# A value bias added in SBUF by GpSimd in place of TensorE's bias products

## The chip, the core and the metric

The kernel runs on one core of a Trainium2 chip. The metric is the device time of one launch in microseconds, median of several runs; lower is better.

## The reference

One layer of a transformer-like network on x of 1 x 256 channels x 96 x 96 pixels, all in f32. Cut to what matters here:

```python
def conv(fuse, Wq, bq, Wk, bk, Wv, bv):      # fuse = x normalised over the channels
    # filters of |fuse|, a query product, a maximum: they give mask
    fuse_Value = einsum('oc,bchw->bohw', Wv, fuse) + bv[None, :, None, None]
    return fuse_Value + fuse_Value * mask
x = x + conv(_ln_c(x), ...)
t = tokens(x)                                # 9216 tokens of 256
t = t + ffn(_ln_t(t), ...)                   # the 4607 tokens of highest weight go through 256 -> 1024 -> 256
```

The change is about `fuse_Value`: a product of every token with Wv (256 x 256), and bv added to each token.

## The kernel before

The pixels lie as 9216 tokens by 256 channels, in three thirds (b = 0 to 2) and six steps (k = 0 to 5). A (k, b) is 512 tokens: four tiles of 128 tokens on the partitions. All of x1 stays in SBUF in `rows`, [128, third, tile, 260], with 256 channels and four more words. The engines are programmed by hand, each with its own order, and hand over by semaphores; loops over steps are hardware loops (`Fori`).

Stage 1 does the following for each (k, b):
- VectorE takes statistics of the four tiles (L742) of step k + 1, turns the twelve tiles of a step into means and variances (`moments`, L693 to L701), and after ScalarE's square root (L516) into scale and shift (`rstd`, L707 to L715, and L748).
- ScalarE normalises x into `v_tok` (L525, four instructions).
- TensorE transposes the four tiles to channels on partitions (L1183, eight instructions, `transpose1`).
- ScalarE copies them from PSUM to `v_st` (`hold_v`, L537), and for b = 0 also their absolute values to `vabs` (L536).
- VectorE makes the absolute values for b = 1 and 2 (the sign operation, L754), and reduces `v_st` to the largest and least magnitude (`extremes`, L756 and L758).
- TensorE makes the value product (`value`, by `product`): for each of the four tiles first the bias product at L1167, whose weights are three rows of ones and which moves the bias, split into three bf16 parts on three partitions, and then two f32 products with Wv (L1171, each of which has two records). Two tiles go to one PSUM bank, banks 6 and 7.
- ScalarE puts the results into `rows` over x, two tiles at a time (`keep_value`, L542).

ScalarE's order is `hold_v` of the third before, `normalise` of this one, for b = 2 the square root of the next step, `keep_value` of the third two before. TensorE's is `transpose1` of the next third, `value` of this one. The value product waits for bank 6 or 7 of the third before to be emptied. VectorE's is, per step: statistics and moments of step k + 1, extremes of (k, 0), the wait for the square root, scale and shift, extremes of (k, 1) and of (k, 2). The value products of step 5 are made later, in stages 2 and 3.

The bias is split by GpSimd (`bias_split`, L432 to L439, a chain of small operations) at the start. VectorE waits for its end at L777 before `stage1(0)`, because the split uses parts of `vabs`, and TensorE waits at L1197 behind its first transposes. Otherwise GpSimd has nothing to do in stages 1 and 2. In stage 3 it adds squares (L452) and later issues DMAs.

Stage 2 rounds the absolute values to levels and takes a few of their Fourier coefficients. Stage 3 makes the query product, its maxima, the gate (`apply_gate`, L860, multiplies the values in `rows` in place), adds x by a DMA, and takes the second statistics. Stage 4 picks the tokens, stage 5 runs them through the two layers.

Of the kernel before, what the change touches and what calls it, by code (L numbers as in the profile page):

```python
# [25 lines left out]
P = 128  # L26
C = 256
HALVES = C // P
# [72 lines left out]
def layer_kernel(nc, x, wq, wv, bq, bv, wr, b2, br, w1, b1, w2, const_f, const_i, const_b, digits, fwd_basis,  # L101
# [16 lines left out]
    with ctx:  # L118
        def sb(name, shape, dt=f32, until=ctx):
            return until.enter_context(nc.sbuf_tensor(name, shape, dt))  # L120

        def sem(name):
            return ctx.enter_context(nc.semaphore(name))
# [7 lines left out]
        b2_s = sb("b2_s", [P, C])  # L131
        br_s = sb("br_s", [P, 1])
        b1_s = sb("b1_s", [P, HT])
        stats = sb("stats", [P, TPS, 6])
        mean = sb("mean_s", [P, TPS])[:, :]
        small = sb("small", [P, 14, TPS])
# [128 lines left out]
        bias_in = sem("bias_in")  # L265
        consts_in = sem("consts_in")
        bias_parts = sem("bias_parts")
        fwd_in = sem("fwd_in")
        x_in = [sem(f"x_in{b}") for b in range(THIRDS)]

# [8 lines left out]
        s1_abs = sem("s1_abs")  # L279
        s1_mm = sem("s1_mm")  # L280
        s1_ext = sem("s1_ext")

        s2_level = sem("s2_level")
        s2_q = sem("s2_q")
# [63 lines left out]
        def _(sp):  # L348
# [2 lines left out]
            sp.dma_start(cf[:, :], const_f).then_inc(first_in, 16)  # L351
            sp.dma_start(wv_s[:, :, :], wv.rearrange("(h p) n -> p h n", p=P)).then_inc(first_in, 16)
            sp.dma_start(bias_f[:, 0:C], bq).then_inc(bias_in, 16)
            sp.dma_start(bias_f[:, C:2 * C], bv).then_inc(bias_in, 16)
            sp.dma_start(cb[:, :], const_b).then_inc(first_in, 16)
            with sp.Fori(1, STEPS) as k:
                for b in range(THIRDS):
                    sp.wait_ge(x_in[b], 16 * k)
                    sp.dma_start(rows[:, b, bass.ds(TPC * k, TPC), 0:C],
                                 x_v[b, bass.ds(k, 1)].rearrange("k p (j n) -> p (k j) n", j=TPC)).then_inc(x_in[b], 16)  # L360
# [57 lines left out]
        def _(pool):  # L418
# [20 lines left out]
                pool.tensor_tensor(bias_s[:, :], part_b[0], part_b[2], ALU.add).then_inc(bias_parts, 1)  # L439

            bias_split()


            def add_x(k, b):
# [242 lines left out]
        def _(dve):  # L687
# [58 lines left out]
            def norm(k):  # L746
                rstd(k, s1_stats, N1, s1_sd, free=None if isinstance(k, int) and k == 0 else THIRDS * k)
                dve.scalar_tensor_tensor(small[:, 5, :], mean, -1.0, small[:, 4, :], ALU.mult, ALU.mult).then_inc(s1_norm, 1)  # L748

            def extremes(k, b):  # L750
                c = THIRDS * k + b
                dve.wait_ge(s1_vst, c + 1)
                if b > 0:
                    dve.tensor_single_scalar(vabs[:, b, bass.ds(k, 1), :].rearrange("p k n -> p (k n)").bitcast(i32), v_st[b].bitcast(i32),  # L754
                                             NO_SIGN, ALU.bitwise_and)
                dve.tensor_reduce(high_of[:, :, bass.ds(c, 1)], v_st[b].rearrange("p (h a n) -> p h a n", h=HALVES, a=1), AX.X, ALU.max,  # L756
                                  apply_absolute_value=True)
                dve.tensor_reduce(low_of[:, :, bass.ds(c, 1)], v_st[b].rearrange("p (h a n) -> p h a n", h=HALVES, a=1), AX.X, ALU.min,  # L758
                                  apply_absolute_value=True).then_inc(s1_mm, 1)
# [14 lines left out]
                statistics1(0, b)  # L774
            moments(0, EPS_C, s1_stats, N1)
            norm(0)
            dve.wait_ge(bias_parts, 8)  # L777
            stage1(0)
            with dve.Fori(1, STEPS - 1) as k:
                stage1(k)  # L780
            stage1(STEPS - 1, ahead=False)
# [74 lines left out]
            def apply_gate(k, b):  # L856
                if b == 0:
                    dve.wait_ge(s3_gate, k + 1)
                r = rows[:, b, bass.ds(TPC * k, TPC), 0:C].rearrange("p j (g m) -> p j g m", m=GROUPS)
                dve.tensor_tensor(r, r, gate_of_third(b), ALU.mult).then_inc(s3_gated, 1)  # L860

# [298 lines left out]
        def _(pe):  # L1160
            def product(k, b, lhs, banks, w, bias, ready, done, used):
                for jj in range(2):
                    for j in (2 * jj, 2 * jj + 1):
                        o = ps[:, banks[jj], (j % 2) * C:(j % 2 + 1) * C]
                        if j % 2 == 0:
                            used(jj)
                        pe.matmul(o, constb("ones")[0:3, :], bias, start=True, stop=False)  # L1167
                        for h in range(HALVES):
                            if jj == 0 and j == 0:
                                ready(h)  # L1170
                            ins = pe.matmul(o, lhs[:, h * CHUNK + j * P:h * CHUNK + (j + 1) * P], w[:, h, :], start=False, stop=h == HALVES - 1)  # L1171
                    ins.then_inc(done, 1)

            def later(k, b, n):
# [9 lines left out]
                ins.then_inc(s1_tr, 1)  # L1184

            def value(k, b):
                product(k, b, v_st[b], (6, 7), wv_s, bias_s[:, C:2 * C], lambda h: pe.wait_ge(s1_vst, THIRDS * k + b + 1), s1_val,
                        lambda jj: None if isinstance(k, int) and k == 0 and b == 0 else pe.wait_ge(s1_out, 2 * (THIRDS * k + b - 1) + jj + 1))

            def stage1(k):  # L1190
# [3 lines left out]

            pe.wait_ge(first_in, 16 * 3)
            transpose1(0, 0)
            pe.wait_ge(bias_parts, 8)  # L1197
            stage1(0)
            with pe.Fori(1, STEPS - 2) as k:
                stage1(k)  # L1200
            for b in range(2):
                transpose1(STEPS - 2, b + 1)
                value(STEPS - 2, b)
            transpose1(STEPS - 1, 0)
            transpose1(STEPS - 1, 1)
            value(STEPS - 2, 2)
# [268 lines left out]
```

## Time and profile before

| | us |
|---|---|
| median of 3 timed runs | 635.44 (634.11 to 635.88) |
| profiled execution, its time | 629.88 |
| profiled execution, its span | 628.2 |
| TensorE busy in the span | 487.5 (78%) |
| VectorE busy | 432.6 (69%) |
| ScalarE busy | 255.0 (41%) |
| GpSimd busy | 156.8 (25%) |
| 144 bias products of L1167, median of one | 0.278 |

Of the 144 bias products 60 are those of the value in steps 0 to 4. The profile names engines as PE (TensorE matmul), PEld (TensorE weight load, beside PE), DVE (VectorE), ACT (ScalarE), POOL (GpSimd) and SP (SyncE, which issues DMAs). In its 40 slices, of 15.7 us each, a digit is the busy share in tenths. PEclk is the TensorE clock granted, as a share of the full one. Records of matmuls overlap, so their durations don't add up to the time that they take; the chain of waits gives each its share.

### The profile page before, as it was taken

Reading aid. Unit: us, or ns where it says so; the run is one execution under the profiler, and the core shown is the slowest. Engines: PE = TensorE matmul, PEld = TensorE weight load, DVE = VectorE, ACT = ScalarE, POOL = GpSimd, SP = SyncE. Lnnn points to the kernel's source line nnn. Section 1 sums busy time; section 2 is a strip of 40 time slices with the busy share of each in tenths; the row PEclk is TensorE's granted clock in tenths of the full one; section 3 lists DMA queues with packets and bytes.
Section 4 is the critical chain, followed back from the end, with each engine's and each line's share of the span. In section 5 each row is a group of like instructions: output and inputs, shape, how many; then the busy total and the mean of one; then the engine's idle time right before and its main releaser. Section 6 shows DMA issues by size and latency. Waiting matters only on the chain.

```text
span 628.2 us, 8414 instructions
## 1 busy us (share of the span) xinstructions
PE 487.5 (78%) x2648; PEld 359.9 (57%) x2648; DVE 432.6 (69%) x1103; ACT 255.0 (41%) x401; POOL 156.8 (25%) x141
## 2 busy tenths in 40 slices
PE   0699999487999999999000025899999999999970
PEld 0466666365455554445000014689989989989970
DVE  4578776797214599999968894897776776776310
ACT  2477778465534456677233300342232232232100
POOL 3300000000315465445200003402352352252050
PEclk9999999789999999999655555799999999999995
DMA  9950000001104578899796201200120120120010
GB/s 288 286 189 0 0 0 1 0 1 51 34 17 74 111 135 236 240 212 285 208 284 260 107 1 33 69 0 19 51 68 20 48 69 26 44 68 25 9 59 9
DMA packets 33914, 57.15 MB, mean 91 GB/s; under 512 B 3670, under 2 KB 24284, under 8 KB 33756
## 3 DMA queue, kind: packets, MB, share of 16 engines
q1 hardware_dynamic: 20444, 37.80, 17.4%
q0 software_dynamic: 13440, 18.96, 15.0%
q8 instruction: 17, 0.28, 0.2%
q14 instruction: 13, 0.11, 0.0%
HBM read 33.00 MB, written 23.74 MB: 90 GB/s over the span
## 4 chain that ended last, share of the span: by engine, by line
PE 60%; DVE 22%; issue 6%; DMA 4%; POOL 3%; DVEq 2%; ACT 1%; SPq 0%; ACTq 0%; POOLq 0%
PE ps L1346 16%; PE ps L1332 16%; PE ps L1171 16%; PE ps L1167 3%; DVE stats L869 3%; DVE arena L892 3%; PE ps L1183 3%; DMA rows<-in_x 2%; DVE vabs L804 2%; DVE qmax L843 2%; PE ps L1300 2%; DVE rows L860 1%; PE ps L1313 1%; DVE arena L985 1%; DVE arena L988 1%
## 5 line engine op out<-in xcount | busy, mean ns | idle before, releaser
L452 POOL TENSOR_TENSOR arena<-arena 128x512 f32<-128x512 f32 x36 | 47.4, 1406 | 167.5 <-ACT arena L592 167.5
L658 ACT ACTIVATE act_out<-ps,b_s 128x512 f32<-128x512 f32 x72 | 49.4, 688 | 89.9 <-PE ps L1332 89.9
L1171 PE MATMUL ps<-wv_s,arena 128*128 128x256 f32 x288 | 84.2, 416 | 0.0
L1171 PE MATMUL ps<-wq_s,arena 128*128 128x256 f32 x288 | 82.1, 406 | 0.7 <-ACT arena L600 0.7
L475 POOL DMA_INDIRECT got<-token_table,idx_get x36 | 37.1, 1031 | 182.1 <-DVE res L1118 97.2
L1346 PE MATMUL ps<-w_hi,hid_hi 128*128 128x256 f32 x288 | 81.4, 283 | 0.0
L1346 PE MATMUL ps<-w_lo,hid_hi 128*128 128x256 f32 x288 | 80.8, 281 | 0.0
L1346 PE MATMUL ps<-w_hi,hid_lo 128*128 128x256 f32 x288 | 80.8, 281 | 0.0
L1332 PE MATMUL ps<-ln_hi,w_hi 128*128 128x512 f32 x144 | 57.8, 401 | 1.2 <-ACT ln_hi L664 0.8
L1171 PEld LDWEIGHTS ps<-wv_s,arena 128*128 128x128 f32 x288 | 50.3, 194 | 13.1 <-issue 0.7
L1332 PE MATMUL ps<-ln_lo,w_hi 128*128 128x512 f32 x144 | 57.6, 400 | 0.0
L1332 PE MATMUL ps<-ln_hi,w_lo 128*128 128x512 f32 x144 | 57.3, 398 | 0.0
L1171 PEld LDWEIGHTS ps<-wq_s,arena 128*128 128x128 f32 x288 | 48.5, 189 | 14.0 <-ACT arena L600 1.8
L1346 PEld LDWEIGHTS ps<-w_hi,hid_hi 128*128 128x128 f32 x288 | 54.5, 189 | 0.4
L1346 PEld LDWEIGHTS ps<-w_lo,hid_hi 128*128 128x128 f32 x288 | 54.4, 189 | 0.4
L1346 PEld LDWEIGHTS ps<-w_hi,hid_lo 128*128 128x128 f32 x288 | 54.4, 189 | 0.0
L843 DVE TENSOR_REDUCE qmax<-ps 128x16 f32<-128x512 f32 x36 | 23.9, 686 | 41.0 <-PE ps L1171 41.0
L1293 PE MATMUL ps<-arena,cb 128*128 128x7 bf16 (+2 forms) x14 | 2.6, 188 | 63.8 <-DVE arena L976 34.4
L1098 DVE TENSOR_TENSOR hid_lo<-act_out,hid_hi 128x512 fp32r<-128x512 f32 x72 | 49.8, 692 | 2.5
L481 POOL DMA_INDIRECT out_tokens<-res,idx_put x36 | 40.1, 1113 | 43.6 <-DVE idx_put L1104 17.3
L592 ACT ACTIVATE arena<-ps 128x1024 f32<-128x1024 f32 x36 | 34.8, 1017 | 28.3 <-PE ps L1255 28.3
L1096 DVE CAST hid_hi<-act_out 128x512 fp32r<-128x512 f32 x72 | 30.6, 425 | 20.3 <-ACT act_out L658 20.3
(166 smaller groups left out, 885.1 us busy)
## 6 DMA issues: line engine op xcount, KB each, us to landing
token_table<-rows SPq DMA_DIRECT2D x18, 520.0 KB, 3.9
rows<-in_x SPq DMA_DIRECT2D x18, 512.0 KB, 5.4
rows<-in_x POOLq DMA_DIRECT2D x18, 512.0 KB, 8.4
out_tokens<-vabs SPq DMA_DIRECT2D x18, 512.0 KB, 6.3
arena<-in_inv_basis SPq DMA_DIRECT2D x18, 256.0 KB, 2.9
w_raw<-in_w SPq DMA_DIRECT2D x2, 1024.0 KB, 6.2
arena<-in_fwd_basis SPq DMA_DIRECT2D x1, 1242.0 KB, 8.1
got<-token_table,idx_get POOLq DMA_INDIRECT x36, 2.9
```

The costliest lines, as they stand in the source:

```text
L452: pool.tensor_tensor(squares[h][:, 0, :], squares[h][:, 0, :], squares[h][:, 1, :], ALU.add).then_inc(s3_sum, 1)
L475: pool.indirect_dma_start(got[b][:, j, :], None, table[:, :], bass.IndirectOffsetOnAxis(idx_get[:, b, j:j + 1].bitcast(u32), 0)).then_inc( ...
L481: pool.indirect_dma_start(out[:, :], bass.IndirectOffsetOnAxis(idx_put[0:n, b, j:j + 1].bitcast(u32), 0), res[0:n, j, :], None).then_inc(s ...
L592: act.activation(squares[h].rearrange("p r n -> p (r n)"), ps[:, 2 * h:2 * h + 2, :].rearrange("p a n -> p (a n)"), ACT.Square).then_inc(s ...
L658: act.activation(act_out[:, t % 4, :], ps[:, 2 + t % 2, :], ACT.Gelu_apprx_tanh, bias=b1_s[:, t:t + 1]).then_inc(s5_gelu, 1)
L843: dve.tensor_reduce(qmax[:, 2 * jj:2 * jj + 2, :, b], ps[:, query_bank(b, jj), :].rearrange("p (j g m) -> p j m g", j=2, m=GROUPS), AX.X, ...
L869: ins = dve.bn_stats(stats[:, TPC * b + j, :], row(k, b, j)[:, 0:C])
L1096: dve.tensor_copy(hid_hi[b][:, t, :], act_out[:, t % 4, :]).then_inc(s5_hi, 1)
L1098: dve.tensor_tensor(hid_lo[b][:, t, :], act_out[:, t % 4, :], hid_hi[b][:, t, :].bitcast(f32), ALU.subtract).then_inc(s5_split, 1)
L1171: ins = pe.matmul(o, lhs[:, h * CHUNK + j * P:h * CHUNK + (j + 1) * P], w[:, h, :], start=False, stop=h == HALVES - 1)
L1332: ins = pe.matmul(o, w[:, h, ws], x[b][:, h, :], start=i == 0, stop=i == len(products) - 1)
L1346: ins = pe.matmul(o, x[b][:, t, js], w[:, t, :], start=t == 0 and x is hid_hi and w is w2_hi, stop=last)
```

## The change

GpSimd adds bv to the values of steps 0 to 4 in `rows`, in place, after ScalarE has put them there: one instruction of 128 x 1024 for each (k, b), 15 in all, with bv broadcast to 128 partitions (`bv_s`, loaded by one more DMA of 128 KB). The add for (k - 1, b) waits for a point in VectorE's work on (k, b): for b = 1 and 2 until its sign operation has ended, for b = 0 until moments of step k + 1 are done and `v_st` of (k, 0) is there. `product` leaves out the bias products where it is given no bias; the first f32 product then starts the sum. Step 5 keeps its bias products. VectorE's wait for the split goes behind `stage1(0)`, TensorE's ahead of the transposes of step 5. The gate of step 0 waits for all 15 adds.

```diff
@@ sync @@
-            sp.dma_start(bias_f[:, C:2 * C], bv).then_inc(bias_in, 16)
+            sp.dma_start(bias_f[:, C:2 * C], bv[0:3, :]).then_inc(bias_in, 16)
             sp.dma_start(cb[:, :], const_b).then_inc(first_in, 16)
+            sp.dma_start(bv_s[:, :], bv).then_inc(bv_in, 16)
@@ gpsimd @@
             bias_split()
+            def add_bias(k, b, ahead=True):
+                pool.wait_ge(s1_out, 2 * (THIRDS * (k - 1) + b + 1))
+                if b > 0:
+                    pool.wait_ge(s1_sign, (THIRDS - 1) * k + b)
+                else:
+                    pool.wait_ge(s1_vst, THIRDS * k + 1)
+                    if ahead:
+                        pool.wait_ge(s1_stats, N1 * (k + 1) + 4)
+                r = rows[:, b, bass.ds(TPC * (k - 1), TPC), 0:C]
+                pool.tensor_tensor(r, r, by_channel(bv_s[:, :], TPC), ALU.add).then_inc(s1_biased, 1)
+
+            pool.wait_ge(bv_in, 16)
+            with pool.Fori(1, STEPS - 1) as k:
+                for b in range(THIRDS):
+                    add_bias(k, b)
+            for b in range(THIRDS):
+                add_bias(STEPS - 1, b, ahead=False)
@@ vector, extremes @@
                     dve.tensor_single_scalar(vabs[:, b, bass.ds(k, 1), :].rearrange("p k n -> p (k n)").bitcast(i32), v_st[b].bitcast(i32),
-                                             NO_SIGN, ALU.bitwise_and)
+                                             NO_SIGN, ALU.bitwise_and).then_inc(s1_sign, 1)
@@ vector @@
             norm(0)
+            stage1(0)
             dve.wait_ge(bias_parts, 8)
-            stage1(0)
@@ vector, apply_gate @@
                     dve.wait_ge(s3_gate, k + 1)
+                    if isinstance(k, int) and k == 0:
+                        dve.wait_ge(s1_biased, THIRDS * (STEPS - 1))
@@ tensor, product @@
-                        pe.matmul(o, constb("ones")[0:3, :], bias, start=True, stop=False)
+                        if bias is not None:
+                            pe.matmul(o, constb("ones")[0:3, :], bias, start=True, stop=False)
                         for h in range(HALVES):
                             if jj == 0 and j == 0:
                                 ready(h)
-                            ins = pe.matmul(o, lhs[:, h * CHUNK + j * P:h * CHUNK + (j + 1) * P], w[:, h, :], start=False, stop=h == HALVES - 1)
+                            ins = pe.matmul(o, lhs[:, h * CHUNK + j * P:h * CHUNK + (j + 1) * P], w[:, h, :],
+                                            start=bias is None and h == 0, stop=h == HALVES - 1)
@@ tensor, value @@
-                product(k, b, v_st[b], (6, 7), wv_s, bias_s[:, C:2 * C], lambda h: pe.wait_ge(s1_vst, THIRDS * k + b + 1), s1_val,
+                bias = bias_s[:, C:2 * C] if isinstance(k, int) and k == STEPS - 1 else None
+                product(k, b, v_st[b], (6, 7), wv_s, bias, lambda h: pe.wait_ge(s1_vst, THIRDS * k + b + 1), s1_val,
@@ tensor @@
             transpose1(0, 0)
-            pe.wait_ge(bias_parts, 8)
             stage1(0)
             with pe.Fori(1, STEPS - 2) as k:
                 stage1(k)
             for b in range(2):
                 transpose1(STEPS - 2, b + 1)
                 value(STEPS - 2, b)
+            pe.wait_ge(bias_parts, 8)
             transpose1(STEPS - 1, 0)
```

## Rows read from the trace of the kernel before

**Rows 1.** The page's slices of the span: TensorE's busy tenths.
```profile
PE   0699999487999999999000025899999999999970
```

**Rows 2.** Busy time by stretches, one whole step of stage 1 (instructions in brackets).
```profile
core 0: us, PE busy (x) PEld busy (x) DVE busy (x) ACT busy (x) POOL busy (x), PEclk, DMA share, GB/s
57.04:74.92 17.88, 17.88 (x85) 12.03 (x85) 13.95 (x33) 13.19 (x24) 0.00 (x0) 1.00 0.00 0
```

**Rows 3.** The chain of waits, pieces of one third: start, length, what.
```profile
55.75 0.87 PE ps L1183 x8
56.62 0.21 PE ps L1167
56.83 1.06 PE ps L1171 x4
```

**Rows 4.** Who waited for whom, 57 to 75 us: total, times, longest.
```profile
DVE small L707 <- ACT small L516: 3.5, 1, 3.5
```

**Rows 5.** The chain of waits at the start of TensorE's work.
```profile
21.77 1.97 PE ps L1183 x8
23.74 0.32 PE ps L1167
24.06 2.00 PE ps L1171 x4
...
30.64 0.21 PE ps L1167
...
31.91 0.87 PE ps L1183 x8
```

**Rows 6.** Instructions by time, the start: start, length, engine, line, [idle before].
```profile
10.75 1.14 POOL L433 TENSOR_TENSOR vabs<-bias_f,vabs 3x512 f32<-3x512 f32 x1
...
11.23 0.69 DVE L709 TENSOR_TENSOR small<-small 128x12 f32<-128x12 f32 x1
...
18.88 2.06 ACT L525 ACTIVATE arena<-rows,small 128x256 f32<-128x256 f32 x4
...
21.75 4.01 DVE L742 BATCH_NORM_STATS2 stats<-rows 128x6 f32<-128x256 f32 x12 [8.92 <-POOL bias_s L439]
```

**Rows 7.** Instructions by time, the step from 56 us.
```profile
56.55 0.28 PE L1167 MATMUL ps<-bias_s,cb 3*128 3x256 bf16 x1
56.75 1.02 ACT L536 ACTIVATE vabs<-ps 128x1024 f32 x1 [0.24 <-PE ps L1183]
...
58.58 2.07 ACT L525 ACTIVATE arena<-rows,small 128x256 f32 x4
...
65.99 0.17 DVE L709 TENSOR_TENSOR small<-small 128x12 f32<-128x12 f32 x1
...
66.93 0.70 DVE L754 TENSOR_SCALAR vabs<-arena 128x1024 int32 x1
...
69.91 0.69 DVE L754 TENSOR_SCALAR vabs<-arena 128x1024 int32 x1
```

**Rows 8.** All instructions of one line: shortest, median, longest in ns, first and last start.
```profile
L452 POOL TENSOR_TENSOR arena<-arena x36: 1252/1262/1813, 162.3 to 290.8; 128x512 f32<-128x512 f32 x36
...
L756 DVE TENSOR_REDUCE high_of<-arena x18: 1211/1215/1221, 26.6 to 118.8; 128x1024 f32 x12, 128x2 f32<-128x1024 f32 x6
```

**Rows 9.** Instructions by time, stage 3: GpSimd's adds and VectorE's statistics.
```profile
252.69 2.48 POOL L452 TENSOR_TENSOR arena<-arena 128x512 f32<-128x512 f32 x2 [1.07 <-ACT arena L592]
...
253.84 1.39 DVE L869 BATCH_NORM_STATS2 stats<-rows 128x6 f32 x4
```

**Rows 10.** Instructions by time, the end of stage 1.
```profile
109.17 1.05 ACT L542 ACTIVATE rows<-ps 128x512 f32<-128x512 f32 x2
...
115.10 0.69 DVE L754 TENSOR_SCALAR vabs<-arena 128x1024 int32<-128x1024 int32 x1 [0.51 <-ACT arena L537]
...
116.84 1.21 DVE L758 TENSOR_REDUCE low_of<-arena 128x2 f32<-128x1024 f32 x1
118.16 0.69 DVE L754 TENSOR_SCALAR vabs<-arena 128x1024 int32<-128x1024 int32 x1
...
121.47 0.16 DVE L789 TENSOR_TENSOR fin<-fin 128x2 f32<-128x2 f32 x1
```

More of the change, by code:

```diff
@@ L133, in layer_kernel @@
         b1_s = sb("b1_s", [P, HT])
+        bv_s = sb("bv_s", [P, C])
         stats = sb("stats", [P, TPS, 6])
@@ L267, in layer_kernel @@
         bias_parts = sem("bias_parts")
+        bv_in = sem("bv_in")
         fwd_in = sem("fwd_in")
@@ L281, in layer_kernel @@
         s1_ext = sem("s1_ext")
+        s1_sign = sem("s1_sign")
+        s1_biased = sem("s1_biased")
         s2_level = sem("s2_level")
@@ L1454 @@
         "bq": _np.broadcast_to(a["L0_conv_bq"].reshape(1, C), (3, C)),
-        "bv": _np.broadcast_to(a["L0_conv_bv"].reshape(1, C), (3, C)),
+        "bv": _np.broadcast_to(a["L0_conv_bv"].reshape(1, C), (P, C)),
         "wr": _np.broadcast_to(a["L0_ffn_wr"].reshape(1, C), (P, C)),
```

## The prediction

> **What bounds the kernel now.** I read the page's slices first [rows 1]. TensorE is 90% busy or more in slices 2 to 6, the stretch from about 31 to 110 us, and that is stage 1, where the removed products run. So the question is whether TensorE sets the pace there or only waits in a busy-looking way. The table by stretches for one whole step of stage 1 answers it [rows 2]: in 17.88 us TensorE is busy for 17.88, VectorE for 13.95, ScalarE for 13.19 and GpSimd for nothing, at the full granted clock (2.4 GHz). The chain of waits says the same [rows 3]: it goes through TensorE alone, 0.87 us for the eight transposes of a third, then four times 0.21 us of bias product and 1.06 us of value product. That is 0.87 + 4 x 1.27 = 5.95 us a third and 17.9 us a step. What is next is read from the waits of that step [rows 4]: VectorE waits 3.5 us, for ScalarE's square root. VectorE's cycle is thus 17.88 - 3.5 = 14.4 us of work and hand-overs.
>
> Ahead of this stands the start. GpSimd splits the bias until shortly before 21.75 us, and both TensorE's second transposes and VectorE's statistics of step 1 wait for it [rows 5, 6]. After that TensorE runs at the lower of its two levels (1.2 GHz) until 30.6 us (a value group takes 2.00 us and not 1.06).
>
> **The removed products.** There are 15 thirds (steps 0 to 4) with four bias products each, 60 in all. Each is 0.21 us on the chain while TensorE is fast and 0.32 while it is slow [rows 3, 5]. Its record is 0.28 us long, but the records overlap, so I take the chain's share. What the next group's first product would cost without it is not in the trace. The bounds are 0.11 us saved (if half of the 0.21 comes back as the load of the next weights) and 0.28 (the whole record). I take 0.21, because the second f32 product of a group, which follows another f32 product, fits twice into the 1.06. A third then takes 5.95 - 0.85 = 5.1 us, and a step 15.3.
>
> **The start.** The wait for the split moves behind step 4 on TensorE and behind step 0 on VectorE. TensorE's next condition is ScalarE's normalised third (0,1), which ends at 18.88 + 2.06 = 20.94 us [rows 6]. So TensorE goes on at 20.98 instead of 21.77: 0.8 us, and not the 5 us that TensorE's own wait suggests. VectorE's 8.9 us of waiting vanish, but are covered by TensorE, as what VectorE does there is wanted later. Of the bias products of third (0,0) three cost 0.32 and one 0.21, 1.2 us. The low clock takes part of this back. It rose 8.8 us after TensorE had gone on. If it rises 8.8 us after 20.98, thus at 29.8, the third (0,0) ends thus: transposes to 22.95, three groups of 2.00 to 28.95, the rest at the new pace at about 30.4, against 31.9 before. That is 1.5 us. If it rises at the same time as before, it is 1.1 us, and with the whole 0.8 + 1.2 it is 2.0. I take 1.5.
>
> **The steady part.** Behind it stand 14 thirds without a bias product, of 0.85 us each. Twelve of them, (0,1) to (4,0), shorten the chain: 12 x 0.85 = 10.2 us. I check the two covers. VectorE needs 14.4 of the 15.3 us. ScalarE needs, per step, three times 1.0 (copy) + 2.07 (normalise) + 1.2 (two results, 1.05 when back to back), and once 1.0 more (the absolute values) and 0.2 for the root: 14.0 us [rows 7, 10]. Its tightest place is the third with the absolute values: copy, copy and normalise run from 0.2 to 4.1 us behind the start of a value product [rows 7], which now lasts 4.24 us. The next transposes want that result, so 0.1 us is left. If it is missed, it costs at most 0.1 to 0.2 us a step, up to 1 us in all; I take nothing.
>
> **The adds.** GpSimd gets 15 adds of 128x1024 f32. Its nearest row is the add of 128x512 f32 in stage 3: 1252 to 1813 ns, median 1262 [rows 8]; two in a row take 2.48 us [rows 9]. An add of twice the size is thus 2.5 us, with bounds 2.3 (if 0.2 of the 1.26 is a fixed part) and 3.6 (twice the slowest). Here the row shows 1.25 us per 512. The Trainium skill, GPSIMD Engine Reference, section "Performance versus the Vector engine", states 4497 ns for 2048 elements, which as an estimate gives 2.25 us per add, and would make each delay of a sign operation below 0.25 us smaller.
>
> Nobody waits for an add before the gate of step 0 in stage 3, far behind the last add (about 120 us), so the adds cost only what they take from VectorE. The trace shows that such a cost exists: beside GpSimd's work at the start a VectorE operation on 12 elements with two SBUF inputs takes 0.69 us, and ends when GpSimd's ends, where it takes 0.17 otherwise [rows 6, 7]. Statistics beside GpSimd's adds in stage 3, on the other hand, keep their 0.41 us: those of step k in stage 3 take 1.39 us for four and run through an add [rows 9]. The reductions are of that kind (one input, one element per cycle: 1.21 us for 1024), the sign operation is not (0.69 us for 1024, two a cycle) [rows 7, 8]. The Trainium skill, SBUF — State Buffer, section "Who interferes with whom", rules that a reduction never contends and that an instruction in a two-port mode is blocked wholly until GpSimd ends; by that rule the sum stands as it is and the slower rival below has no chance.
>
> Each add starts when the sign operation ends. From there the two reductions give cover until the next VectorE operation: 69.91 - 66.93 = 2.98 us less 0.70 of sign, 2.28 us, less 0.08 for the wake-up: 2.2 us [rows 7]. Third 0: the next is a wait for the root, free. Third 2: statistics follow, free. Third 1: the sign operation of third 2 follows, delayed by 2.5 - 2.2 = 0.3 us. VectorE's cycle becomes 14.7 us, below 15.3. So nothing is lost in steps 1 to 4.
>
> **The tail.** The last step has no cover by TensorE. What ends stage 1 is VectorE's extremes of (5,2), and ahead of them its extremes of (5,1), which start at 115.10 when ScalarE delivers [rows 10]. ScalarE gets there by work of its own without a gap: normalise twice, keep twice, hold, normalise, hold. TensorE's faster (4,1) and (4,2) can't move that, and VectorE goes from 115.10 to 118.05 and could start the last sign at 118.05 instead of 118.16. These two thirds give 0.1 us in place of 1.7. The add of (5,1) runs 115.9 to 118.4 and delays the last sign by 0.3 us. The add of (5,2) ends about when the first small operation with two inputs comes (121.47, 3.3 us after the sign's start), no more than 0.1 us. Together -0.2 us (0 to -1.5).
>
> **The small rest.** One more load of 128 KB stands behind the constants in SyncE's queue, ahead of the x of step 1; SyncE's issue takes some 0.4 us, and x of step 1 isn't wanted before TensorE has done step 0. Nothing. Stages 2 to 5 are the same instructions.
>
> **Sum.** 1.5 + 10.2 - 0.2 = 11.5 us. Against the profiled execution (629.88 us, span 628.2) this is 618.4; that execution lies 5.6 us below the median 635.44 of the timed runs, so the forecast is 635.44 - 11.5 = 623.9. Its own bounds: a start of 1.1 to 2.0, ScalarE's tight place up to -1, the tail 0 to -1.5: 623.2 to 626.1, and about 2 us more either way for where the median of a few runs falls.
>
> **Rivals.**
> - ScalarE becomes the bound, as its order (hold, normalise, keep) ties each product to the third before. If a third takes 5.4 us in place of 5.1, twelve thirds give 0.55 each: 1.5 + 6.6 - 0.2 = 7.9, 627.5. Against it: 14.0 of 15.3 us, and the one tight place. Chance 0.07.
> - VectorE becomes the bound, as the adds last 3.6 us. Then third 1 loses 1.4 us, third 0 loses 0.9 (the small operations behind the root have two inputs): 16.7 us a step, 1.4 x 4 lost, and in the tail 1.4 + 1.2. Gain 11.7 - 8.2 = 3.5: 632. For it speaks the slowest add; against it that most are at the minimum. It decides from adds of 3.1 us (2.2 of cover and 0.9 of slack). Chance 0.08.
> - The products cost less than their share of the chain (0.11 each): 13 thirds of 0.44, 5.7 and the start's 0.8, less 0.2: 629.1. Chance 0.05.
> - Slower: the reductions can't run beside GpSimd's reads after all, and VectorE and GpSimd take turns. No row shows a reduction from SBUF beside an add. A step is then 14.4 + 3 x 2.5 = 21.9 us on VectorE, 4.0 more than now, four times 16, in the tail 7.5, less the start's 1.5: +22, 657. It turns slower from 3.5 us blocked a step. Statistics that run through adds speak against it. Chance 0.05.
> - The change doesn't do what it says (the adds come late and the gate of stage 3 waits): the adds end near 120 us, the gate comes behind 175. Left out.
>
> **Chances.** The forecast 0.75 and the four rivals, in all 1. Within 0.3% (1.9 us, what a measurement of this kernel can tell from no change) falls part of the second rival and little else: 0.04. Slower 0.05, faster 0.91. The range 621.5 to 628.5 holds the forecast and the first rival, 0.82.
>
> **What the profile would show.** A stretch of one step in the middle should be 15.3 us, with TensorE busy throughout; the chain should have 0.87 and 4.24 per third. TensorE should go on at 20.98 and the clock rise near 29.8. GpSimd's adds should be 2.5 us, and the sign of third 2 should lie about 2.58 us behind the end of that of third 1 and not 2.28. VectorE's wait for the root should fall from 3.5 to about 0.6 us. The forecast is wrong if the wait of TensorE for ScalarE grows per third, if the reductions get longer than 1.22 us, or if an add is over 3.1 us.

## The result and the profile after

The changed kernel takes 614.30 us (median of 4 runs, 613.58 to 616.28), the kernel before 634.78 in the same comparison (631.52 to 635.88). The ratio is 0.9691 with a 95% interval of 0.9646 to 0.9735, a gain of 17 to 22 us. Compared a second time (`after_again` below), it gains 17.1 us. I had forecast 623.9 with a range of 621.5 to 628.5: the sign and the place were right, the size was not. All ratios compare fast executions; of the kernel `f32_bias`, met further down, only one of four was fast (759.08 us) and the profiled one was not, so it has no ratio.

The page of the changed kernel: VectorE's share has gone up from 69% to 71%, TensorE's down from 78% to 76%.

```profile
span 614.6 us, 8361 instructions
...
PE 464.7 (76%) x2577; PEld 358.5 (58%) x2588; DVE 435.0 (71%) x1103; ACT 254.1 (41%) x401; POOL 192.1 (31%) x156
...
PE   0699983879999999995000064999999999999960
...
DVE  6599998972043999999778866987667677667310
```

Slices are 15.4 us here. Counting from 0, TensorE had 9 in slices 2 to 6 [rows 1]; now slice 5 has 8 and slice 6 has 3, as stage 1 ends in it. Two whole steps of stage 1, as busy time by stretches (the columns are those of [rows 2]):

```profile
50.08:64.52 14.44, 13.73 (x76) 11.91 (x75) 14.01 (x34) 13.57 (x25) 7.10 (x4) 1.00 0.00 0
64.52:78.96 14.44, 13.73 (x75) 11.80 (x74) 14.01 (x33) 13.49 (x25) 7.09 (x4) 1.00 0.00 0
```

A step is 14.44 us in place of 17.88, and the engine with no room left is VectorE (14.01 busy, the rest hand-overs). In [rows 4] it waited 3.5 us for ScalarE's root. Now VectorE has no wait in the list for one of these steps, and TensorE waits:

```profile
PEld ps L1212 <- issue: 1.1, 1, 1.1
PE ps L1212 <- ACT arena L550: 0.7, 1, 0.7
```

The instructions of the step by time, to be held beside [rows 3] and [rows 7]. L1199 is the value product, L1212 the transposes, L779 the sign operation, L459 GpSimd's add:

```profile
57.83 3.62 PE L1199 MATMUL ps<-wv_s,arena 128*128 128x256 f32 x16
...
58.54 0.70 DVE L779 TENSOR_SCALAR vabs<-arena 128x1024 int32 x1
...
59.42 2.37 POOL L459 TENSOR_TENSOR rows<-rows,bv_s 128x1024 f32 x1 [1.81 <-DVE vabs L779]
...
61.28 1.04 PE L1212 MATMUL ps<-cf,arena 128*128 128x128 f32 x8
61.40 0.94 DVE L779 TENSOR_SCALAR vabs<-arena 128x1024 int32 x1
...
62.16 3.62 PE L1199 MATMUL ps<-wv_s,arena 128*128 128x256 f32 x16
```

The 16 records of a value product now take 3.62 us from the first start to the last end. From one value product to the next is 62.16 - 57.83 = 4.33 us, where it was 5.96. (The distance ahead of the third with the absolute values is 5.25 us, as TensorE waits there.) So a third has lost 1.63 us on TensorE, 0.41 for each bias product, and not the 0.85 (0.21 each) that I took from the chain. Three such thirds are 13.0 us, which is below VectorE's cycle.

All adds, and all sign operations (shortest, median, longest):

```profile
L459 POOL TENSOR_TENSOR rows<-rows,bv_s x15: 2343/2362/2382, 39.7 to 101.0; 128x1024 f32 x12, 128x1024 f32<-128x1024 f32 x3
...
L779 DVE TENSOR_SCALAR vabs<-arena x12: 684/696/945, 28.8 to 100.0; 128x1024 int32 x8, 128x1024 int32<-128x1024 int32 x4
```

An add is 2.36 us. The sign of third 2 (61.40) ends 0.25 us late, as the add of third 1 runs until 61.79.

The start, beside [rows 5] and [rows 6]:

```profile
10.78 1.14 POOL L438 TENSOR_TENSOR vabs<-bias_f,vabs 3x512 f32<-3x512 f32 x1
10.84 1.11 DVE L726 TENSOR_TENSOR small<-small 128x12 f32<-128x12 f32 x1
...
12.67 1.14 POOL L440 TENSOR_TENSOR vabs<-vabs 3x512 f32<-3x512 f32 x1
12.70 1.14 DVE L736 SCALAR_TENSOR_TENSOR small<-small 128x12 f32<-128x12 f32 x1
...
22.72 1.97 PE L1212 MATMUL ps<-cf,arena 128*128 128x128 f32 x8 [3.98 <-ACT arena L550]
24.48 4.81 PE L1199 MATMUL ps<-wv_s,arena 128*128 128x256 f32 x16
...
29.12 1.04 PE L1212 MATMUL ps<-cf,arena 128*128 128x128 f32 x8
```

Two small operations of VectorE stood a whole GpSimd operation each, and TensorE went on at 22.72 us, later than before. Its value product nevertheless ended at about 29.1, 2.8 us earlier than in [rows 5], as TensorE left its lower level some 4 us after it had gone on and not 8.8. At the lower level the 16 records would have taken about 7 us by estimate (0.43 us a record, from groups of four at that level); they took 4.81. The level is read from the lengths of records here: the granted clock of the profile reads 1.00 from 16 to 31 us in both kernels. But four value records took 2.08 us from 23.99 us in the kernel before, as they do in `f32_bias` where the granted clock reads 0.50, and 1.13 us later on.

The end of stage 1 (VectorE's reduction over all extremes) is at 121.15 us before and at 103.15 after, 18.0 us earlier. The two profiled spans differ by less, 13.6 us. Of the missing 4.4 us, 3.2 are seen at the start of stage 3, where TensorE's clock fell in this execution; the other 1.2 lie behind the router.

```profile
142.00:146.00 4.00, 3.21 (x11) 1.05 (x12) 0.06 (x1) 2.36 (x4) 1.72 (x2) 1.00 0.20 50
146.00:150.00 4.00, 4.00 (x10) 2.50 (x10) 0.00 (x0) 2.66 (x4) 2.35 (x3) 0.54 0.26 81
150.00:154.00 4.00, 4.00 (x11) 2.07 (x11) 0.00 (x0) 0.60 (x1) 0.90 (x1) 0.60 0.00 0
154.00:158.00 4.00, 4.00 (x17) 2.32 (x16) 0.69 (x1) 1.63 (x3) 0.00 (x0) 1.00 0.00 0
```

TensorE had been busy for 3.21 of the 4.00 us ahead of the fall. At a granted clock of 0.54 and 0.60 the first query maximum came 13.9 us behind the first squares, against 10.7 before. Whether this is the change's is taken up with the experiments.

### The profile page after: what moved, and what is told of

Same layout as the page of the kernel before. It is cut to its first block, busy times and chain, and to the rows that moved or that the text cites. A ratio compares the mean times of both kernels' runs of the same rounds, so it can differ in the third digit from the quotient of the medians.

```text
span 614.6 us, 8361 instructions
## 1 busy us (share of the span) xinstructions
PE 464.7 (76%) x2577; PEld 358.5 (58%) x2588; DVE 435.0 (71%) x1103; ACT 254.1 (41%) x401; POOL 192.1 (31%) x156
## 3 DMA queue, kind: packets, MB, share of 16 engines
q0 software_dynamic: 13440, 18.96, 15.4%
## 4 chain that ended last, share of the span: by engine, by line
PE 45%; DVE 27%; issue 10%; DMA 9%; ACT 3%; DVEq 2%; POOL 2%; SPq 0%; ACTq 0%; POOLq 0%
PE ps L1362 17%; PE ps L1376 15%; DMA rows<-in_x 7%; PE ps L1199 6%; DVE stats L896 3%; DVE arena L919 3%; DVE vabs L829 2%; DVE qmax L868 2%; DVE stats L767 2%; PE ps L1330 2%; ACT arena L550 2%; DVE rows L887 1%; POOL out_tokens L506 1%; PE ps L1343 1%; DVE arena L1012 1%
## 5 line engine op out<-in xcount | busy, mean ns | idle before, releaser
L1199 PE MATMUL ps<-wq_s,arena 128*128 128x256 f32 x288 | 82.1, 406 | 0.7 <-ACT arena L625 0.7
L1199 PE MATMUL ps<-wv_s,arena 128*128 128x256 f32 x288 | 71.9, 400 | 0.0
L1199 PEld LDWEIGHTS ps<-wv_s,arena 128*128 128x128 f32 x288 | 55.0, 199 | 8.4 <-issue 0.6
L1199 PEld LDWEIGHTS ps<-wq_s,arena 128*128 128x128 f32 x288 | 48.5, 189 | 14.1 <-ACT arena L625 1.8
L459 POOL TENSOR_TENSOR rows<-rows,bv_s 128x1024 f32 (+1 forms) x15 | 35.4, 2363 | 46.1 <-DVE small L726 32.3
```

The lines of the kernel that those rows point to most:

```text
L459: pool.tensor_tensor(r, r, by_channel(bv_s[:, :], TPC), ALU.add).then_inc(s1_biased, 1)
```

## The experiments

Medians and ratios, each against the kernel before on the same chip; "step" is the distance of VectorE's statistics in the middle of stage 1, "end" that of stage 1.

| kernel | us | ratio (95%) | step | end |
|---|---|---|---|---|
| before | 634.78 | 1 | 17.88 | 121.1 |
| changed | 614.30 | 0.9691 (0.9646 to 0.9735) | 14.44 | 103.2 |
| waits_only | 631.55 | 0.9995 (0.9966 to 1.0024) | 17.88 | 119.7 |
| no_bias | 612.37 | 0.9701 (0.9654 to 0.9748) | 14.18 | 101.3 |
| unordered | 624.44 | 0.9881 (0.9833 to 0.9928) | 16.35 | 113.7 |
| wide_bias | 619.61 | 0.9810 (0.9763 to 0.9856) | 16.07 | 112.8 |
| f32_bias | 798.59 (759.1 to 810.3) | none | 22.84 | 164.1 |
| rows64 | 629.96 | 0.9976 (0.9955 to 0.9997) | 17.90 | 120.3 |
| full_rows | 609.35 | 0.9635 (0.9593 to 0.9676) | 14.91 | 105.9 |
| full_rows_waits | 609.32 | 0.9629 (0.9585 to 0.9673) | 14.9 | 106.3 |
| after_full | 606.35 | 0.9598 (0.9552 to 0.9643) | 14.42 | 102.3 |
| after_again | 614.82 | 0.9729 (0.9686 to 0.9771) | 14.42 | 102.3 |
| best | 606.64 | 0.9603 (0.9563 to 0.9642) | 14.18 | 102.8 |

### What is the start worth?

waits_only, from the kernel before:

```diff
             norm(0)
-            dve.wait_ge(bias_parts, 8)
             stage1(0)
+            dve.wait_ge(bias_parts, 8)
@@ tensor, stage1 @@
                     transpose1(*later(k, b, 1))
+                    if isinstance(k, int) and k == 0 and b == 0:
+                        pe.wait_ge(bias_parts, 8)
                     value(k, b)
@@ tensor @@
             transpose1(0, 0)
-            pe.wait_ge(bias_parts, 8)
             stage1(0)
```

> The kernel before with only its two waits for the bias split moved: VectorE's behind step 0, TensorE's from ahead of the second transposes to ahead of the first value product. All bias products stay. My forecast's term for the start: TensorE goes on at about 21.0 us and the kernel is 0 to 1 us faster. Rival (the early rise of TensorE's clock in the changed kernel, at about 26 us and not 30.6, comes from the earlier start): the first value product ends 3 us sooner and the kernel is 3 us faster.

The time is the same within 0.3%. TensorE went on at 22.66 us, later than in the first profile before, and was at its higher level from the second group on, with all bias products in place. Stage 1 ended 1.4 us sooner than in that profile. So the early rise does not come from the bias products' absence. Nor does the late start of 22.7 us belong to the change: in wide_bias, whose start is that of the kernel before, the first transposes begin at 16.7 us as well, and in full_rows at 15.1. It depends on how VectorE's small operations meet GpSimd's split: two of them stand beside whole GpSimd additions in wide_bias too (1.04 and 1.15 us), in the kernel before none is longer than 0.69. The stretch at the start of stage 3 doesn't need the change either: from the first squares to the first query maximum it is 13.8 us in waits_only, where nothing near it is changed, 13.9 in the changed kernel, 10.7 in the kernel before and 10.8 in unordered, which has the change. The granted clock fell there, for 3 to 7 us, in nine of twelve profiles (f32_bias left aside), and not in those of the kernel before, unordered and wide_bias. What makes it fall, and in how many executions of each kernel, is not shown; 3 us is within the spread of the kernel before (628.5 to 635.9 us over all comparisons).

### Does VectorE set the pace, and what do the adds take from it?

no_bias, from the changed kernel; the value of steps 0 to 4 gets no bias:

```diff
-            pool.wait_ge(bv_in, 16)
-            with pool.Fori(1, STEPS - 1) as k:
-                for b in range(THIRDS):
-                    add_bias(k, b)
-            for b in range(THIRDS):
-                add_bias(STEPS - 1, b, ahead=False)
@@ vector, apply_gate @@
-                    if isinstance(k, int) and k == 0:
-                        dve.wait_ge(s1_biased, THIRDS * (STEPS - 1))
```

> The changed kernel without GpSimd's 15 adds: the value of steps 0 to 4 gets no bias at all, and all else is as in the changed kernel. Theory 1 (in the changed kernel VectorE sets the pace of stage 1, with 14.44 us a step, and the adds take from it only the delay of the sign operation of third 2): a step takes 14.2 us, the sign operation is back at 0.69 us, the time is 1 to 2 us below the changed kernel. Rival (the adds cost nothing, VectorE's own work is 14.44): a step stays 14.4 us and the time is the same. Rival (TensorE still sets the pace): TensorE has no idle time in a step.

VectorE by time:

```profile
60.24 0.68 DVE L771 TENSOR_SCALAR vabs<-arena 128x1024 int32 x1
60.84 1.22 DVE L773 TENSOR_REDUCE high_of<-arena 128x1024 f32 x1
61.97 1.21 DVE L775 TENSOR_REDUCE low_of<-arena 128x1024 f32 x1
63.09 4.00 DVE L759 BATCH_NORM_STATS2 stats<-rows 128x6 f32 x12
```

The step is 14.18 us, the sign operation back at 0.68. The adds cost 0.26 us a step, and VectorE's own 14.18 is the bound; it has no wait in the list here either. TensorE's wait for ScalarE (0.7 us a step) is there without adds too. The totals don't tell the two kernels apart (0.9701 and 0.9691), the trace does.

unordered, from the changed kernel:

```diff
                 pool.wait_ge(s1_out, 2 * (THIRDS * (k - 1) + b + 1))
-                if b > 0:
-                    pool.wait_ge(s1_sign, (THIRDS - 1) * k + b)
-                else:
-                    pool.wait_ge(s1_vst, THIRDS * k + 1)
-                    if ahead:
-                        pool.wait_ge(s1_stats, N1 * (k + 1) + 4)
```

> The changed kernel with adds that wait only for ScalarE's result, not for VectorE's sign operation or moments. Theory (an add blocks a sign operation or a small one with two inputs when it overlaps it): an add then falls on a sign operation or on small ones at random, VectorE's step goes from 14.44 to 15 to 16.5 us, the sign operations show up to 2.4 us, and the kernel is 2 to 8 us slower than the changed one. Rival (the order doesn't matter, as GpSimd is quick enough): the same within 1 us.

```profile
56.53 2.36 POOL L453 TENSOR_TENSOR rows<-rows,bv_s 128x1024 f32 x1 [2.77 <-ACT rows L561]
57.74 1.18 DVE L712 TENSOR_TENSOR small<-stats 128x12 f32<-128x12 f32 x1
...
61.18 2.35 POOL L453 TENSOR_TENSOR rows<-rows,bv_s 128x1024 f32 x1 [2.29 <-ACT rows L561]
61.97 0.22 DVE L726 RECIPROCAL small<-small 128x12 f32<-128x12 f32 x1
62.23 1.33 DVE L728 TENSOR_TENSOR small<-small 128x12 f32<-128x12 f32 x1
```

The step is 16.35 us and the kernel 10 us slower than the changed one, more than the 2 to 8 that I had written down. The loss is not where I had looked for it first (the sign operations; only one of them reaches 1.6 us) but at two small operations with two SBUF inputs a step: on 12 elements they take 1.18 and 1.33 us, each until the add beside it has ended, and 0.17 otherwise. That is 2.2 us, and 14.18 + 2.2 = 16.4. VectorE has no wait in this step and still sets the pace. The second of them lies between the root and ScalarE's next work, so ScalarE waits 2.3 us. The timing of the adds is worth 10 of the change's 20 us.

### What does a bias product cost TensorE?

The disputed cost. wide_bias, from the kernel before, one product of 512 columns per bank:

```diff
-                        pe.matmul(o, constb("ones")[0:3, :], bias, start=True, stop=False)
+                        if j % 2 == 0:
+                            pe.matmul(ps[:, banks[jj], :].rearrange("p (a n) -> p a n", a=2), constb("ones")[0:3, :],
+                                      bias.rearrange("p (a n) -> p a n", a=1).broadcast_to([3, 2, C]), start=True, stop=False)
...
-                            ins = pe.matmul(o, lhs[:, h * CHUNK + j * P:h * CHUNK + (j + 1) * P], w[:, h, :], start=False, stop=h == HALVES - 1)
+                            ins = pe.matmul(o, lhs[:, h * CHUNK + j * P:h * CHUNK + (j + 1) * P], w[:, h, :], start=False, stop=j % 2 == 1 and h == HALVES - 1)
```

> The kernel before, with one bias product of 512 columns for each PSUM bank in place of two of 256, in the value and the query product. The same columns are moved, but there are half as many changes between bf16 and f32 products. Theory (a bias product costs 0.21 us of its own and about 0.2 us more around it, as the weights on either side can't be loaded ahead): a bank goes from 2.54 to about 2.25 us, a third of stage 1 from 5.96 to 5.4, a step from 17.9 to 16.1 to 16.3 us, the kernel 8 to 10 us faster. Rival (a bias product costs the 0.21 us that the chain gives it, half of that its columns): a bank 2.43, a step 17.2 us, the kernel 3 us faster.

The step is 16.07 us: with half the products and the same columns, 0.30 us is saved per product left out. A third of the changed kernel lost 0.41 us for each bias product, so 0.11 us of it goes with the columns and 0.30 with the product as such. The columns can't be the main cost.

f32_bias, from the kernel before:

```diff
-                        pe.matmul(o, constb("ones")[0:3, :], bias, start=True, stop=False)
+                        pe.matmul(o, one_f[0:1, :], bias[0:1, :], start=True, stop=False)
@@ one_f is a tile [3, 128] of ones in f32; value, and the query likewise @@
-                product(k, b, v_st[b], (6, 7), wv_s, bias_s[:, C:2 * C],
+                product(k, b, v_st[b], (6, 7), wv_s, bias_f[:, C:2 * C],
```

> The kernel before, with the bias products in f32 (one row of ones, one row of bias) in place of bf16 (three rows), so nothing switches type; twice the passes over the columns. Theory (the change of type costs 0.2 us around a bias product): a tile is 4 f32 records and 2 more at 0.216 us each, 1.30 us, as long as the 1.27 before. A step stays near 17.9 to 18.3 us. Rival (the cost lies in having three products a tile or in the few rows, whatever the type): 0.216 x 6 + 0.2 = 1.5 us a tile, a step of 20.5 us, the kernel 14 us slower in stage 1.

TensorE's products by time, then its weight loads (the bias product is L1169, the value product L1173):

```profile
71.12 0.69 PE L1169 MATMUL ps<-bias_f,one_f 1*128 1x256 f32 x2
...
71.74 1.13 PE L1173 MATMUL ps<-wv_s,arena 128*128 128x256 f32 x4
72.80 0.69 PE L1169 MATMUL ps<-bias_f,one_f 1*128 1x256 f32 x2
...
71.11 0.29 PEld L1169 LDWEIGHTS ps<-bias_f,one_f 1*128 1x128 f32 x2 [0.33 <-issue]
71.74 0.73 PEld L1173 LDWEIGHTS ps<-wv_s,arena 128*128 128x128 f32 x4 [0.33 <-issue]
```

A tile takes 72.80 - 71.12 = 1.68 us though nothing changes type, more than the 1.3 and the 1.5 that theory and rival gave, and the weight load stands idle 0.33 us on either side. The bias product has 0.62 us where two records of 0.216 would be 0.43, and the value records keep their 1.06. The theory of a change of type fell here. What was left to try is the number of rows. This kernel was also at the lower clock for long; that is told below.

full_rows, from the kernel before:

```diff
-        bias_s = sb("bias_s", [3, 2 * C], bf16, until=early)
+        bias_s = sb("bias_s", [P, 2 * C], bf16, until=early)
@@ gpsimd @@
+            pool.memset(bias_s[:, :], 0.0).then_inc(bias_zero, 1)
...
-                pool.tensor_tensor(bias_s[:, :], part_b[0], part_b[2], ALU.add).then_inc(bias_parts, 1)
+                pool.wait_ge(bias_zero, 1)
+                pool.tensor_tensor(bias_s[0:3, :], part_b[0], part_b[2], ALU.add).then_inc(bias_parts, 1)
@@ product @@
-                        pe.matmul(o, constb("ones")[0:3, :], bias, start=True, stop=False)
+                        pe.matmul(o, constb("ones"), bias, start=True, stop=False)
```

> The kernel before, with all bias products (value and query) on 128 rows in place of three: rows 3 to 127 of the bias are zeros. Same type, same count, same columns. Theory (a product of few rows between products of 128 rows costs about 0.2 us around it, as the weights of the next can't be loaded ahead, whatever the type): a tile is 4 x 0.216 + 0.11 to 0.16 = 1.0 us in place of 1.27, a third 4.9, and VectorE's own cycle of 14.2 us bounds the step: 14.2 to 14.6, the kernel 14 to 18 us faster, near the changed one, and more if stage 3 gains. Rival (it is the change of type between bf16 and f32): a tile stays 1.27 and a step 17.9 us, time as before.

Its chain of waits, a bias product, and the weight loads, where no idle time stands before the bias product's:

```profile
60.79 0.11 PE ps L1170
60.90 0.87 PE ps L1174 x4
61.77 0.11 PE ps L1170
...
60.42 0.10 PEld L1170 LDWEIGHTS ps<-bias_s,cb 128*128 128x128 bf16 x1
60.63 0.27 PE L1170 MATMUL ps<-bias_s,cb 128*128 128x256 bf16 x1
60.63 0.73 PEld L1174 LDWEIGHTS ps<-wv_s,arena 128*128 128x128 f32 x4
```

The same product, count and columns on 128 rows: 0.11 us, and the four records behind it 0.87 in place of 1.06. A tile is 0.98 us in place of 1.27. The weights of the bias product are loaded from 60.42 us, 0.21 us ahead of the product at 60.63, while the records of the tile before still run. This settles the cost of a bias product at 0.41 us: 0.11 for its columns and 0.3 for its three rows, of which 0.1 shows on its own piece of the chain and 0.2 on the f32 products' piece, where I didn't look for it. The step is 14.91 us and not the 14.2 to 14.6 that I expected: 3 x 4.77 = 14.3 on TensorE and 0.6 while it waits for ScalarE's normalised third. The total gains more than the changed kernel, as the query products of stage 3 gain too: from the first query maximum to the end of the router it is 154.1 us, and 161.1 in the kernel before and in the changed one.

rows64: the same with `constb("ones")[0:64, :]` and `bias[0:64, :]`.

> The kernel before with its bias products on 64 rows (three of bias, the rest zeros). It tells few rows from not all rows. If only all 128 rows let the weights be loaded ahead, a tile stays 1.27 us and a step 17.9 us, time as before. If it is a matter of few rows, 64 do as well as 128: 0.97 us a tile, 14.9 us a step, 24 us faster.

```profile
62.82 0.09 PEld L1170 LDWEIGHTS ps<-bias_s,cb 64*128 64x128 bf16 x1 [0.33 <-issue]
63.03 0.73 PEld L1174 LDWEIGHTS ps<-wv_s,arena 128*128 128x128 f32 x4
64.09 0.09 PEld L1170 LDWEIGHTS ps<-bias_s,cb 64*128 64x128 bf16 x1 [0.33 <-issue]
```

A tile is 64.09 - 62.82 = 1.27 us, as with three rows. Of the numbers tried, 1, 3 and 64 rows pay and 128 do not; where between 64 and 128 it turns wasn't tried.

The same weight loads in the kernel before show that the reading was to be had beforehand. Each bias product's load stands idle 0.33 us ahead of it and starts with its product, not before:

```profile
71.01 0.09 PEld L1167 LDWEIGHTS ps<-bias_s,cb 3*128 3x128 bf16 x1 [0.33 <-issue]
71.01 0.28 PE L1167 MATMUL ps<-bias_s,cb 3*128 3x256 bf16 x1
71.22 0.73 PEld L1171 LDWEIGHTS ps<-wv_s,arena 128*128 128x128 f32 x4
72.28 0.09 PEld L1167 LDWEIGHTS ps<-bias_s,cb 3*128 3x128 bf16 x1 [0.33 <-issue]
```

### A version that beats both

after_full is the changed kernel with full_rows' edit for the 84 bias products that it keeps.

> The changed kernel, with the bias products that it keeps (the value of step 5, the query products of stage 3) on 128 rows. Theory of the few rows: these 84 products save 0.25 us each on TensorE; of stage 3's step some of it shows where TensorE is waited for, 2 to 8 us in all, and the fall of TensorE's clock at the start of stage 3 may go. Rival (stage 3 is bound by VectorE): under 2 us.

606.35 us, a ratio of 0.9598 to the kernel before; its stretch from first query maximum to router is 154.3 us, 6.8 less than in the changed kernel. The low clock at the start of stage 3 was still there, though shorter.

full_rows_waits is full_rows with the edit of waits_only.

> The kernel with bias products on 128 rows, and the two waits for the split moved as far as they can be: VectorE's behind step 0, TensorE's ahead of the first value product. No adds on GpSimd. Theory: without the adds' delay of a sign operation (0.24 us a step) and with 128 rows everywhere, this is 1 to 3 us below the changed kernel and level with it plus full rows. Rival (TensorE's bias work still counts): a step stays above 14.5 us.

609.32 us, as full_rows: the rival held, a step stays at 14.9 us. With after_full a step is 14.42 us and stage 1 ends at 102.3 us, here at 106.3. So the adds of GpSimd still gain in stage 1 when bias products are cheap. The totals, 3.0 us apart on the same chip, don't settle it: the intervals of the two ratios overlap.

best is after_full with one tile of third 1 added behind third 2:

```diff
-                r = rows[:, b, bass.ds(TPC * (k - 1), TPC), 0:C]
-                pool.tensor_tensor(r, r, by_channel(bv_s[:, :], TPC), ALU.add).then_inc(s1_biased, 1)
+                add_tiles(k, b, 0, TPC - 1 if b == 1 else TPC)
+                if b == 2:
+                    if not ahead:
+                        pool.wait_ge(s1_ext, 6)
+                    add_tiles(k, 1, TPC - 1, 1)
```

> The changed kernel with the bias products that it keeps on 128 rows, and one of the four tiles of third 1 added behind third 2, so that the add of third 1 (three tiles, 1.8 us) ends before the next sign operation. Theory: the sign operation is back at 0.69 us and VectorE's step at 14.18 us in place of 14.43; 1.0 to 1.3 us less than the changed kernel with 128 rows alone (606.35), and 8 to 10 us below the changed kernel. Rival (the fixed part of an add and the longer work in third 2 take it back): no gain over it.

```profile
59.74 1.82 POOL L454 TENSOR_TENSOR rows<-rows,bv_s 128x768 f32 x1 [1.82 <-DVE vabs L789]
...
61.73 0.68 DVE L789 TENSOR_SCALAR vabs<-arena 128x1024 int32 x1
```

The mechanism held (sign operation 0.68 us, step 14.18), the gain did not show: 606.64 against 606.35. In its profile stage 1 ended 0.5 us later, as TensorE left its lower level later at the start (the transposes behind the first value product start at 29.70 and not 28.32 us), stage 2 took 0.5 us more, and the stretch of low clock at the start of stage 3 was longer by 1.4. The 0.5 us of stage 2 may be the tile that is added there; it wasn't tried without it.

after_again is the changed kernel unaltered.

> The changed kernel once more, to stand beside the next ones on the same chip and to see what varies. If TensorE's clock at the start of stage 3 (low from 146 to 153 us in its first profile) is a matter of the single execution, the times spread over some 3 us, as those of the kernel before do; the step of stage 1 stays 14.44 us in any case.

614.82 us, with a spread of 2.2 us (613.2 to 615.4; the first comparison went to 616.3) where some 3 were expected. On the same chip best is 8.2 us below it, and the intervals of the two ratios don't overlap. Stage 1 ended at 102.3 us, and from the first squares to the first query maximum was 13.8 us again. So it isn't shown that the low clock there is a matter of the single execution: both profiles of this kernel have it, with the same length.

## Why the prediction was wrong in size

- **What bounds the kernel**: right. TensorE alone set the step of 17.88 us. The term that failed is the next one.
- **The removed products**: mis-sized, and this is the step that put the result outside the range. The forecast took 0.21 us each, with bounds of 0.11 and 0.28; it is 0.41. The bounds came from the bias product's own piece of the chain and own record. The argument for the middle, that a second f32 product fits twice into 1.06, divided a stretch that already held part of the cost: without the bias product four records take 0.865. In full_rows the same 1.06 becomes 0.87. Nor were the bounds of this term carried into the sum: by 0.28 a step would have been 0.84 us shorter still, and that stood in no bound. (The bounds that were added up come to 626.6 at the upper end, and not to 626.1.) TensorE's third went from 5.96 to 4.33 us and not to 5.1.
- **Whose cycle is next**: VectorE's 14.4 us, and 14.7 with the adds, were read nearly right (14.18 and 14.44). I kept it as a cover with 0.9 us of slack; with TensorE at 13.0 it became the bound, so that a step gained 3.44 us and not 2.55. Without this bound it would have been at most 3.96: TensorE's own step, with its wait for ScalarE, is 13.92 us (its value products start at 39.58, 53.49 and 67.41 us). The rival in which VectorE becomes the bound named the right engine by a wrong way: it wanted adds of 3.1 us, and they were 2.36.
- **The adds**: sized well, 2.36 us against 2.5 within 2.3 to 3.6, and the delay of the sign operation of third 2 0.25 us against 0.3. Here the page's estimate (the Trainium skill, GPSIMD Engine Reference, section "Performance versus the Vector engine") of 2.25 us was nearer. The place where they cost was right, and unordered shows the price elsewhere.
- **The slower rival**: excluded. Reductions beside adds took 1207 to 1222 ns, as without. The rule of the Trainium skill, SBUF — State Buffer, section "Who interferes with whom", holds on both sides: one-input reductions don't stand; the sign operation, of two elements a cycle, and two-input operations stand until GpSimd ends (0.94 us and not 0.70 in the changed kernel, up to 1.33 and not 0.17 in unordered).
- **The start**: nearly right as a sum, wrong in its parts. TensorE went on at 22.7 and not at 20.98 us, as its first transposes were late by 1.7, which is no effect of the change; the clock rose 4 us behind that and not 8.8. In the profiles it came to 2.8 us and not 1.5. Some 1.4 of the 2.8 are in waits_only too, where all bias products stay (the transposes behind the first value product start at 30.34 us, and at 31.75 before), so the forecast 1.5 stands nearer than its working deserves. Moved waits alone gave no time that can be measured in the total.
- **The tail**: as forecast. From the extremes of (5,0) to the end of stage 1 it is 8.9 us before and after; the last two value products gave nothing.
- **The ledger**: 18.0 us at the end of stage 1, 2.8 of them by the end of the first value product (1.5 forecast), 15.2 behind it (10.0 forecast). All stages behind have the same instructions, and from the first query maximum to the router the same 161.1 us. The medians differ by 20.5 and 17.1 us in the two comparisons, and the 18.0 lies between them.
- **The ScalarE rival, and the tight place**: the forecast let copy, copy and normalise (4.1 us) hide behind a value product of 4.24 us, took nothing for it and at most 0.2 us a step. The value product became 3.5 us long, so TensorE loses 0.9 us a step there (0.7 of it as idle time). This cost nothing only because VectorE's cycle is longer; in full_rows it is in the step.

## What to carry to other kernels

Price an instruction on TensorE by the distance between the neighbours without it, not by its own piece of the chain. Look at the idle time of the weight loads around it: 0.33 us ahead of each bias product's load, and a load that starts only with its product, go with the loss here, and both are gone with 128 rows. Try padding a small product that stands between products of 128 rows to all 128 rows with zeros before moving its work to another engine; here that alone was worth 24 us, more than the change, and both together 27. When work is added on GpSimd beside VectorE, time it behind the last operation of two inputs or two elements a cycle; the order of the waits was worth 10 us here. And when a bound is removed, work out the next engine's cycle as the new step for every bound of the term, not only for the middle.

## What was not expected of the hardware

A product of 64 rows cost TensorE as much as one of three (1.27 us a tile), one of 128 rows of zeros and ones 0.3 us less. The Trainium skill, TensorE: Matmul & The Clock Gate, section "Why this matters for your kernels", says that a single product of 32 rows takes the time of one of 128; that may be so for one product; between f32 products of 128 rows the runs here show 0.3 us more for 3 and for 64 rows.

The clock can stay low while TensorE is busy nearly throughout. In f32_bias, whose bias products have one row and two records each, a stretch of stage 3 reads:

```profile
250.00:290.00 40.00, 38.95 (x75) 18.78 (x76) 5.88 (x9) 7.50 (x10) 6.51 (x6) 0.50 0.10 18
290.00:330.00 40.00, 39.64 (x77) 18.91 (x77) 6.58 (x12) 7.02 (x9) 7.62 (x7) 0.50 0.28 48
```

TensorE is 97 and 99% busy at half clock. In stage 1 its four value records of a tile took 2.08 us until 66 us and 1.13 from 68 us on, although TensorE had no pause from 40 us on (the granted clock reads 1.00 for both). Its fastest execution, with a mean granted clock of 0.82 against 0.90, takes 127 us more than the kernel before. 144 tiles by 0.41 us are 59 of them, by estimate; that most of the rest is the clock is likely, but not worked out. Why the clock stays low isn't shown; whether it is the one row or the f32 form with one row wasn't tried apart.
